# Expert loop of a fused block on Trainium2: the order in which scatter-adds wait for one another, told by a table

**Profile.** How to read it: one execution, slowest core, us unless ns; L and a number is a source line. 1 busy time by engine, 2 the same in 40 slices (tenths; PEclk the granted TensorE clock), 3 DMA queues, 4 the chain that set the end, 5 groups by cost and what they waited for, 6 DMA issues and landing times. The chain is left out here.

```text
span 1994.3 us, 30417 instructions
## 1 busy us (share of the span) xinstructions
PE 1773.7 (89%) x10004; PEld 1340.7 (67%) x10005; DVE 1023.3 (51%) x2021; ACT 814.7 (41%) x1471; POOL 508.9 (26%) x431
## 2 busy tenths in 40 slices
PE   5999998599999999949999999999842799999995
PEld 4777776577777777618888888888632566666663
DVE  6776775457877766654344344333349422222221
ACT  4777675445455545333332233232134133222221
POOL 3222221024333334310000000000015244444443
PEclk9999999799999999979999999999876899999998
DMA  3221122422323333464344244234142255555553
GB/s 133 72 92 68 68 75 98 150 70 80 99 85 89 89 110 89 132 203 91 90 119 109 73 122 122 56 111 118 42 188 103 52 92 94 95 89 91 93 92 61
DMA packets 105660, 194.83 MB, mean 98 GB/s; under 512 B 11024, under 2 KB 30224, under 8 KB 103184
## 3 DMA queue, kind: packets, MB, share of 16 engines
q1 hardware_dynamic: 89488, 156.51, 25.6%
q0 software_dynamic: 16128, 37.76, 10.7%
HBM read 114.02 MB, written 63.44 MB: 89 GB/s over the span
## 5 line engine op out<-in xcount | busy, mean ns | idle before, releaser
L1666 DVE TENSOR_TENSOR lv_oT<-lv_pv,lv_oT 128x512 fp32r<-128x512 f32 x128 | 88.1, 690 | 266.0 <-ACT lv_oT L1556 265.4
L1556 ACT CAST lv_oT<-lv_pv 128x512 fp32r<-128x512 f32 x128 | 75.1, 588 | 344.5 <-PE lv_pv L1808 344.5
L114 PE MATMUL lv_out<-lv_wvo,lv_oT 128*128 128x512 f32 x512 | 202.3, 395 | 0.0
L116 PE MATMUL lv_out<-lv_wvo,lv_oT 128*128 128x512 f32 x512 | 201.8, 394 | 0.0
L115 PE MATMUL lv_out<-lv_wvo,lv_oT 128*128 128x512 f32 x512 | 201.3, 393 | 0.0
L2022 POOL DMA_INDIRECT out<-ex_y,ex_to_row x72 | 114.4, 1589 | 200.4 <-DMA out<-ex_y,ex_to_row 140.0
L1518 POOL COPY front<-lv_x 128x512 f32<-128x512 f32 x32 | 18.5, 618 | 551.5 <-DMA out<-front 474.7
L2237 DVE TENSOR_TENSOR ex_gated<-ex_gu_ps,ex_gated 128x256 f32<-128x256 f32 x72 | 30.6, 425 | 223.0 <-ACT ex_gated L2094 223.0
L2311 PE MATMUL ex_y_ps<-ex_wd,ex_aT 128*128 x288 | 137.6, 600 | 2.0 <-issue 1.2
L114 PE MATMUL ex_gu_ps<-ex_wgu,ex_hT 128*128 x288 | 120.9, 420 | 12.6 <-issue 9.6
L2101 ACT ACTIVATE ex_y<-ex_y_ps,ex_share 128x512 f32<-128x512 f32 x72 | 49.6, 689 | 177.3 <-DMA out<-ex_y,ex_to_row 160.6
(11 more groups left out here) (310 smaller groups left out, 4396.6 us busy)
## 6 DMA issues: line engine op xcount, KB each, us to landing
lv_probs<-probs SPq DMA_DIRECT2D x96, 256.0 KB, 3.9
ls_qr<-ls_turned SPq DMA_DIRECT2D x128, 128.0 KB, 2.4
probs<-ls_parts SPq DMA_DIRECT2D x64, 256.0 KB, 2.4
front<-in_x SPq DMA_DIRECT2D x8, 1024.0 KB, 5.4
xa_xres<-in_x SPq DMA_DIRECT2D x8, 1024.0 KB, 5.3
front<-x SPq DMA_DIRECT2D x8, 1024.0 KB, 5.9
lv_xres<-x SPq DMA_DIRECT2D x8, 1024.0 KB, 8.0
h<-front SPq DMA_DIRECT2D x8, 1024.0 KB, 5.0
```

Of the source, the lines that this page charges most:

```text
L114: nc.tensor.matmul(out, a[0], b[0], start=first, stop=False)
L116: return nc.tensor.matmul(out, a[1], b[0], start=False, stop=last)
L1556: nc.scalar.copy(oT[0][:, t % 2, :, b * S:(b + 1) * S], pv_ps[b % 2][:, :].rearrange("p (h q) -> p h q", h=NH)).then_inc(s["o_hi"], 1)
L1666: nc.vector.tensor_tensor(oT[1][part], pv_ps[b % 2][:, :].rearrange("p (h q) -> p h q", h=NH), oT[0][part].bitcast(F32), ALU.subtract).the ...
```

**Timings so far.**

- time, median of 3: 1988.89 us
- profiled execution: time, span: 1996.2 us, 1994.3 us
- busy share of the span: TensorE, VectorE, ScalarE, GpSimd: 89%, 51%, 41%, 26%
- GpSimd, indirect adds (L2022): 72, 114.4 us busy; 200.4 us idle ahead of them, 140.0 of it until an earlier add
- an add from issue to landing, median: 4.8 us
- ScalarE, writing `ex_y` (L2101): 72, 49.6 us busy; 177.3 us idle ahead of them, 160.6 of it until an add
- stretch 1700 to 1800: TensorE, VectorE, ScalarE, GpSimd busy: 95.4, 27.3, 29.1, 47.8 of 100 us
- granted TensorE clock in that stretch: 1.00

**Reference program.**

```python
logits = ht @ router_w                       # ht: 4096 x 512
topv, topi = jax.lax.top_k(softmax(logits), 2)
topv = topv / jnp.sum(topv, axis=-1, keepdims=True)
w_dense = zeros((t, 8)).at[arange(t)[:, None], topi].set(topv)
g = jnp.einsum('td,edf->tef', ht, w_gate)    # d 512, f 256
u = jnp.einsum('td,edf->tef', ht, w_up)
eo = jnp.einsum('tef,efd->ted', jax.nn.silu(g) * u, w_down)
moe = jnp.einsum('te,ted->td', w_dense, eo)
return moe + sh                              # sh: the shared expert
```

**Change tried.** The adds of even and of odd tiles now raise a semaphore each (`summed0`, `summed1`). An add always waits for all earlier adds of its own parity. Of the other parity it waits for a count that GpSimd loads into a register from a table with one entry a tile: all earlier ones where the expert changes or a tile is empty, one fewer where tile n has the same expert as tile n - 1 (whose tokens are then other ones). VectorE makes the table with five more operations ahead of the loop. ScalarE's wait for a free `ex_y` becomes a wait for the adds of its parity. The constants grow by 72 columns.

```diff
--- before.py
+++ after.py
@@ -55,7 +55,8 @@
 C_TOKEN = C_COUNT + P
 C_FIRST = C_TOKEN + NT
 C_PAD = C_FIRST + E
-C_END = C_PAD + 1
+C_ADDS = C_PAD + 1
+C_END = C_ADDS + NTE
 
 
 def constants():
@@ -77,6 +78,7 @@
     c[:, C_TOKEN:C_TOKEN + NT] = np.arange(NT)[None, :] * P + row[:, None] + 1
     c[:, C_FIRST:C_FIRST + E] = E - np.arange(E)[None, :]
     c[:, C_PAD] = T + row + 1
+    c[:, C_ADDS:C_ADDS + NTE] = 16 * ((np.arange(NTE)[None, :] + 1) // 2)
     return c
 
 
@@ -1947,6 +1949,8 @@
     expert_f = sb("ex_expert_f", [P, NTE], F32)
     expert = sb("ex_expert", [P, NTE], I32)
     source = sb("ex_source", [P, NTE], U32)
+    adds_before = sb("ex_adds_before", [P, NTE], I32)
+    same_f, filled = same_tile[:, 0, 0, :], same_tile[:, 0, 1, :]
     share = sb("ex_share", [P, NTE], F32)
     from_row = [sb(f"ex_from_row{i}", [P, UE], U32) for i in range(2)]
     to_row = [sb(f"ex_to_row{i}", [P, UE], U32) for i in range(2)]
@@ -1961,7 +1965,7 @@
     names = """const_in rms_in wd_in wgu_in0 wgu_in1 wgu_in2 wgu_in3 wgu_in4
         wgu_in5 wgu_in6 wgu_in7 ones zeroed pad_rows scaled wgu_hi wgu_lo route delta gap ranked
         count_mm same hot placed placed_all indexed to_rows gather0 gather1 gather2 gather3 hT_mm hT_hi hT_lo gu_mm silu
-        gated aT_mm aT y_mm y_sb summed settled""".split()
+        gated aT_mm aT y_mm y_sb summed0 summed1 settled""".split()
     s = {n: sem("ex_" + n) for n in names}
     every = slice(None)
 
@@ -2013,15 +2017,23 @@
 
             def add(k, i, r):
                 n = k * UE + i
+                if isinstance(n, int) and n < 3:
+                    earlier = n // 2 * 16 + n % 2 * 16
+                else:
+                    column = adds_before[0:1, n:n + 1] if isinstance(n, int) else adds_before[0:1, bass.ds(n, 1)]
+                    earlier = pool.value_load(column, min_val=16, max_val=NTE // 2 * 16)
                 pool.wait_ge(s["to_rows"], k + 1)
                 pool.wait_ge(s["y_sb"], n + 1)
 
+                if not (first(k) and i < 2):
+                    pool.wait_ge(s[f"summed{i % 2}"], (k * (UE // 2) + i // 2) * 16)
+
                 if not (first(k) and i == 0):
-                    pool.wait_ge(s["summed"], n * 16)
+                    pool.wait_ge(s[f"summed{(i + 1) % 2}"], earlier)
                 settle(pool, s["settled"])
                 nc.gpsimd.indirect_dma_start(
                     out_dram, bass.IndirectOffsetOnAxis(ap=to_row[r][:, i:i + 1], axis=0), y[:, i % 2, :], None,
-                    compute_op=ALU.add).then_inc(s["summed"], 16)
+                    compute_op=ALU.add).then_inc(s[f"summed{i % 2}"], 16)
 
             def sources(k, r):
 
@@ -2035,7 +2047,8 @@
             def targets(k, r):
 
                 if not (isinstance(k, int) and k < 2):
-                    pool.wait_ge(s["summed"], (k - 1) * UE * 16)
+                    for j in range(2):
+                        pool.wait_ge(s[f"summed{j}"], (k - 1) * (UE // 2) * 16)
                     settle(pool, s["settled"])
                 nc.gpsimd.tensor_copy(to_row[r][:, :], tokens(k)).then_inc(s["to_rows"], 1)
 
@@ -2060,7 +2073,8 @@
                 turn(m * 2 + 1, 1, True)
                 turn(m * 2 + 2, 0, True)
             turn(NTE // UE - 1, 1, False)
-            pool.wait_ge(s["summed"], NTE * 16)
+            for j in range(2):
+                pool.wait_ge(s[f"summed{j}"], NTE // 2 * 16)
 
         @block.scalar
         def _(act):
@@ -2093,11 +2107,11 @@
                     act.wait_ge(s["aT_mm"], n - 1)
                 nc.scalar.activation(gated[:, i % 2, :], gu_ps[i % 2][:, 0:F], ACT.Silu).then_inc(s["silu"], 1)
 
-            def result(n, i):
+            def result(n, i, pairs):
                 act.wait_ge(s["y_mm"], n + 1)
 
                 if not isinstance(n, int) or n >= 2:
-                    act.wait_ge(s["summed"], (n - 1) * 16)
+                    act.wait_ge(s[f"summed{i % 2}"], pairs * 16)
                 nc.scalar.activation(y[:, i % 2, :], y_ps[i % 2][:, :], ACT.Copy,
                                      scale=share[:, n:n + 1] if isinstance(n, int) else share[:, bass.ds(n, 1)]
                                      ).then_inc(s["y_sb"], 1)
@@ -2106,7 +2120,7 @@
 
                 n = k * UE + i
                 if not (first(k) and i < 2):
-                    result(n - 2, i)
+                    result(n - 2, i, k * (UE // 2) + i // 2 - 1)
                 silu(n, i)
                 if i < UE - 1 or not isinstance(k, int) or k < NTE // UE - 1:
                     hT_high(n + 1, i + 1)
@@ -2121,8 +2135,8 @@
                     tile(k, i)
             for i in range(UE):
                 tile(NTE // UE - 1, i)
-            result(NTE - 2, UE - 2)
-            result(NTE - 1, UE - 1)
+            result(NTE - 2, UE - 2, NTE // 2 - 1)
+            result(NTE - 1, UE - 1, NTE // 2 - 1)
 
         @block.vector
         def _(dve):
@@ -2217,6 +2231,12 @@
                 step(nc.vector.scalar_tensor_tensor(expert_f[:, :], tiles, start[:, k:k + 1], expert_f[:, :],
                                                     ALU.is_ge, ALU.add))
             step(nc.vector.tensor_copy(expert[:, :], expert_f[:, :]))
+
+            step(nc.vector.tensor_tensor(same_f[:, 1:], expert_f[:, 1:], expert_f[:, :NTE - 1], ALU.is_equal))
+            step(nc.vector.tensor_scalar(filled[:, 1:], tiles[:, 1:], c[:, E - 1:E], None, ALU.is_lt))
+            step(nc.vector.tensor_tensor(same_f[:, 1:], same_f[:, 1:], filled[:, 1:], ALU.mult))
+            step(nc.vector.tensor_copy(same_f[:, 0:1], const[:, C_IDENT + P - 1:C_IDENT + P]))
+            step(nc.vector.scalar_tensor_tensor(adds_before[:, :], same_f[:, :], -16.0, const[:, C_ADDS:C_ADDS + NTE], ALU.mult, ALU.add))
 
             dve.wait_ge(s["placed"], TOPK * NT // PB)
             placed, shares = place_ps[:, 0:NTE], place_ps[:, NTE:2 * NTE]
```

**Forecast.** Serial scatter-adds were taken to bound the expert loop, with TensorE next at about 5.2 us a tile. Savings of 26 us (loop) and 9 (tail), less 1.5 and a little over 1, made 33 us: 1956 us, between 1943 and 1975.

**Effect.** About level: a run takes 0.47% less time than it did.

The changed kernel takes 1979.56 us (median of 7 runs, 1975.81 to 1984.04), and the kernel before took 1990.32 us beside it (7 runs, 1980.19 to 1995.27): a ratio of 0.9953, with an interval of 0.993 to 0.9976. That is 10.8 us less. In a second pair of measurements it was 1977.13 against 1997.96 us, a ratio of 0.9891 (0.9864 to 0.9919), or 20.8 us less. Both lie short of the 33 us that were forecast.

The account below looks back on a forecast made before the run.

Parts of the forecast that it names:

- the line of adds: Expert loop: 72 scatter-adds, each waiting until the one before has landed, issued one in 5.68 us.
- the pace behind it: Expert loop: TensorE goes from 5.61 to about 5.2 us a tile; 64 tiles at 0.41 us save 26 us.
- the tail: Kernel's end: last add starts about 2 us after TensorE stops, in place of 11.5 us, giving 9 us.
- GpSimd's register load, the rival: Expert loop: load from a table in memory takes over 2 us; 0.3 us a tile more gives 2010 us; slower: 0.04.
- the free stretch: Expert loop before the change: tiles where buffers have room and TensorE takes 5.20 us, taken as its next limit.
- The payments: Five small VectorE steps ahead of the loop, 1.5 us, and a little over 1 us for waits that stay.

**Why the forecast was too large: the line of adds was there, but the pace behind it and the tail were misjudged.**

**What was right.** The forecast said that the scatter-adds, each waiting for the one in front, held up the expert loop, and that TensorE would set its pace afterwards. The chain of waits that ended last was made of adds before (15% of the span); after the change it runs through TensorE (19%), and ScalarE's waits for adds ahead of writing its result buffer, 160.6 us before, are gone. GpSimd's register load, the rival by which the kernel would have become slower, does not hold the loop up: with all of these loads left in and only TensorE's own register loads taken out of the loop, every tile took 5.16 us.

**TensorE's pace was misread; this is the main step that failed.** The forecast said that TensorE was held to 5.61 us a tile through the gathers, which wait behind the adds, and would go at 5.2 us without the line of adds; 64 tiles at 0.41 us less made 26 us. The loop became only 14.7 us shorter (398.7 to 384.0 us), because TensorE's tiles came to take about 5.2 and 5.55 us in turn, 5.38 us in the mean. The main cause is a delay inside TensorE's own program, which the kernel before had already: its load of the expert's number from on-chip memory into a register, ahead of each tile's first matmul. A tile is long when GpSimd issues a scatter-add at a certain place in it. Tiles with the add issued 1.6 to 1.9 us after their start took 5.64 us in the mean, tiles with it before 1.35 us took 5.19 us; both the time lost and the place of the add are read from traces. That the load is needed for the loss was shown by taking it away. With one register load ahead of the loop in place of two a tile (all tiles then use one expert's weights, the work being the same) all tiles took 5.16 us with the adds in just those places, the loop took 368.1 us, and the time was 1966.0 against 1998.4 us for the kernel before, a ratio of 0.982.

**The trace of before showed it.** The distance from the group of transposes ahead of a tile's first matmul to that matmul is 0.14 us in a tile without loss. In the kernel before it was over 0.3 us in 46 of the 51 tiles from 16 to 66, while an add was issued 1.35 to 2.1 us into 44 of them, and a gather was waited for in three of them, 2.1 us in all. What these distances had over 0.14 us came to 20.8 us in tiles 5 to 70 before, to 15.1 us after the change, and to nothing without the loads. So the change took away only 5.8 us of this loss, by moving every second add out of the harmful place. Most of the rest, 8.1 us, lies ahead of those transposes: in tiles 5 to 70 they began 8.4 us late in sum before, some of it behind a gather, and 0.2 us late after the change (against 5.01 us into a tile). Had the loads alone been taken out of the kernel before, its adds, 5.6 us apart, might have held TensorE back through the gathers after all; that was not run.

The Trainium skill, in "DMA: Bandwidth & Descriptors", section "Latency and other measured facts", gives `tensor_load` a floor of about 600 ns. No trace here shows the duration of TensorE's register load; what the traces show is that a tile is 0.37 to 0.48 us longer in the mean when its add is issued 1.6 to 2.1 us into it than without the loads.

**Why the free stretch misled.** The 5.2 us came from tiles 7 to 8 of the kernel before. In tiles 6 to 15 the adds kept their own pace of about 5.6 us while TensorE's tiles took 5.13 to 5.20 us, so the add slid through the tile, from 2.4 to 4.7 us into it and on to 1.1 us of a later one. That is outside the stretch of 1.35 to 2.1 us, and those tiles were short. When the add came to 1.6 us, in tile 16, the tile took 5.60 us, the same as the adds' own pace, and add and tile stayed together at that place. After the change nearly every add follows TensorE's result. Behind a short tile the result is ready 0.8 to 0.95 us into the next one and the add is issued 1.0 us later, at 1.8 to 1.96 us, and that tile is long. Behind a long tile the result comes at 0.3 to 0.55 us, the add is issued 0.83 us later, at 1.1 to 1.4 us, and that tile is short. So the loop mostly alternates. The pace read from the stretch was true of TensorE beside adds that drift past and not of TensorE beside adds that keep step with it.

**The tail was mis-sized.** The forecast had the last add 2 us behind TensorE's last matmul, where it was 11.5 us before, and 9 us gained; it came 7.0 us behind it, and the stretch from the last up projection to the last add became 4.5 us shorter. The last five tiles are empty, and the table makes each of them wait for all adds ahead, so they are issued 5.4 to 5.9 us apart, and the last one starts 14.6 us after the last up projection began. With spare rows by parity, so that they need not wait, it was 9.0 us, 1.5 us behind TensorE's last matmul and so close to the forecast, the loop being the same, and the kernel took 1970.9 us against 1998.4 us before (ratio 0.9849), where the changed kernel had 1977.1 against 1998.0 (ratio 0.9891). The forecast named these tiles and gave them and the changes of expert little over 1 us together. Why the waits are there at all: the Trainium skill, "DMA: Bandwidth & Descriptors", section "Rules for kernel authors", says that an accumulating DMA reads its destination and writes it later, and that another write landing in between is lost, so that the earlier DMA's semaphore has to be waited for. No run here let two such adds collide.

**The payments.** The five VectorE steps start 0.2 to 0.3 us apart in the trace, 1.3 us in all, where 1.5 us were forecast. The kernel before with these steps and the larger constants added, and its waits kept, took 1998.6 against 1998.4 us (ratio 0.9995, 0.9974 to 1.0016).

**What the first measurement adds.** Loop and tail give 19 us, and a second pair of measurements had 20.8 us (ratio 0.9891), but the first had 10.8 us (ratio 0.9953, 0.993 to 0.9976). The traces of that first pair differ by 5.7 us at the end of the attention stages, in which no instruction was changed but the load of slightly larger constants. In a second trace of the changed kernel the expert loop began where it did before the change (1566.4 and 1566.3 us), and in the trace without TensorE's loads, which are edited in the loop alone, at 1576.9 us. So the part ahead of the loop varies by some 10 us from one execution to another, and these microseconds are not a cost of the change that repeats. The two measurements differ more in the kernel before (medians of 1990.3 and 1998.0 us) than in the changed one (1979.6 and 1977.1 us); why is not known.

**What stays open.** What part of the add causes the loss was not separated: its issue on GpSimd, or its transfer. Nor is it shown that the load itself lasts longer; the profile does not record it, and the run without it shows only that the loss needs it. That the place of the add decides is read from the tiles of several traces, most clearly from the kernel before, where the add drifted in from outside. Moving the add by work put in front of it was tried twice (a fill on GpSimd, a second scaling on ScalarE). The mean of a tile stayed at 5.4 us both times, since most adds came to lie within 1.35 to 2.1 us again, so neither run shows a gain from moving them; in both runs the tiles with an add past 2.1 us took 5.13 to 5.17 us.

**What to carry to other kernels.**

When a serial wait is taken away, the next engine's pace must be read from tiles in which the other engines stand where they will stand afterwards; a free stretch in which they drift past gives its best case. A slow tile should not be put down to the wait that is to be removed before its idle time is found at that wait: here TensorE waited for gathers for only 2.1 us in the loop of the kernel before. A wait that is dropped by data should be priced for the data that keeps it: here five empty tiles at the end, on the path with nothing behind them. Where a matmul's address comes from a register that is loaded from memory just ahead of it, that load is on TensorE's path, though the profile shows only an engine that looks busy or "issue": take the load away once to learn its price.

**What the hardware showed that was not expected.**

- Where TensorE loads a register from on-chip memory ahead of a tile's matmuls, an indirect, accumulating DMA that GpSimd issues at a certain time before costs time: 5.64 us in the mean for a tile with the add at 1.6 to 1.9 us, 5.16 us for all tiles once the loads were gone. The granted clock was 1.00 and TensorE 98.4 us of 100 busy in a stretch where this happens at every other tile, so neither figure tells of it.
- Two engines that wait for each other in this way fall into a rhythm: adds 4.9 and 5.8 us apart in turn, and tiles of about 5.2 and 5.55 us in turn, through most of the loop.
- A GpSimd fill of 0.53 us ahead of each add left the loop nearly as it was: 385.2 us, against 384.0 and 383.3 us in two traces of the kernel without it. Most adds were issued only 0.1 to 0.25 us later.
